# Attention scores of a head pair: 64-row TensorE tiles with unpadded queries in place of 128-row matmuls with zero-padded queries

## The chip, the cores and the metric

The kernel runs on the 8 cores of one Trainium2 chip, one batch element on each core. There is one launch, and the time is that of the slowest core in device microseconds (us). Lower is better.

## The reference, cut to what matters

For each of 8 batch elements (2048 tokens, 1024 channels, 16 heads of 64) a layer norm is followed by two branches that are added to the input. The feed-forward branch (quantised weights and activations, 4096 hidden units, depthwise convolution, SiLU) is not touched by the change. The attention branch is:

```python
xn = _layernorm(x, axis=-1)
q = (x @ wq_w.T + wq_b).reshape(B, T, H, Dh)      # x is xn here
k = (x @ wk_w.T + wk_b).reshape(B, T, H, Dh)
v = (x @ wv_w.T + wv_b).reshape(B, T, H, Dh)
scores = jnp.einsum('bthd,bshd->bhts', q, k) * scale
attn = jax.nn.softmax(scores, axis=-1)
out = jnp.einsum('bhts,bshd->bthd', attn, v).reshape(B, T, C)
return out @ wo_w.T + wo_b
```

The contraction of a score is over the 64 channels of one head.

## The kernel before, in words

**Two stages.** Attention fills the first 608 us or so of the span; the output projection, the feed-forward branch and the additions fill the rest. All engines run hand-written instruction streams that meet at semaphores.

**The steps of attention.** The 16 heads are taken as 8 pairs, since two heads of 64 channels fill the 128 partitions. A pair and a block of 512 queries make an iteration `it` (32 of them), and an iteration has 16 steps, one for each block of 128 keys: 512 steps in all. In a step `g`
- TensorE makes the scores of both heads (`scores`, lines 503 to 523): two matmuls of 128 keys by 512 queries, into the two halves of one of two 1024-column score buffers in PSUM (`psS`). Both take the same keys `kTv[:, ...]`, all 128 partitions, as the stationary operand. The queries `qz` have a 512-column copy for each head in which the other head's 64 partitions are zero, so that a 128-row contraction gives one head's scores.
- ScalarE takes the exponential of the 1024 columns (`exps`, line 423) into one of 5 buffers `probs`.
- TensorE multiplies the probabilities with the values (`pv`, lines 525 to 540): 8 matmuls of 65 columns, in which the 128x128 piece of `probs` is the stationary operand.

**The order on TensorE** is set by the loop of lines 552 to 560: for step `i` first `scores(i + 1)`, then some pieces of other work, then `pv(i - 1)`. `scores(g)` waits for the exponential of step `g - 2` (line 512), whose score buffer it overwrites; `pv(g)` waits for the exponential of step `g`.

**The pieces** are the projections of coming head pairs and the transposes: "k" and "q" jobs (8 matmuls of 512 columns each, lines 467 and 476), "v" jobs (8 of 256 columns, line 483), "t" and "x" jobs (4 transposes each, lines 489 and 495). A planner in the build (`place_jobs`, lines 190 to 223) puts them into steps by costs, due times and a cap on the work of a step; it uses `evac_steps`, the number of steps for which the PSUM bank (`psQ`, two of them) is taken as busy after a job. `evac_us` sets where VectorE's streaming work goes.

**VectorE** empties `psQ` after every job (`evac`, lines 598 to 637). For a "q" job one instruction (line 613) adds the bias, multiplies with the mask `hmask` and writes 1024 columns, the two padded copies. VectorE also normalises the attention output and streams the feed-forward weights and inputs through their quantisation (lines 662 to 719). GpSimd sets `hmask` with four memsets (line 332) ahead of its first DMA.

**Every matmul of this kernel** is on a 128*128 tile of TensorE. The first steps (up to step `HS` = 10) are mixed with layer norm and the first projections (lines 542 to 551).

The functions that the diff touches:

Of the kernel before, what the change touches and what calls it, by code (L numbers as in the profile page):

```python
# [9 lines left out]
F32 = mybir.dt.float32  # L10
BF16 = mybir.dt.bfloat16
# [12 lines left out]
NQB = T // QB  # L24
# [12 lines left out]
def _build():  # L37
# [22 lines left out]
    E = st.enter_context  # L60
# [27 lines left out]
    nmr = E(nc.sbuf_tensor("nmr", [128, 16], F32))  # L88
    mvar = E(nc.sbuf_tensor("mvar", [128, 2 * 16], F32))
    mvv = mvar.ap().rearrange("p (t k) -> p t k", k=2)  # L90
    hmask = E(nc.sbuf_tensor("hmask", [128, 2], F32))
    ln_w = E(nc.sbuf_tensor("ln_w", [128, 4 * 4], F32))
    shc = E(nc.sbuf_tensor("shc", [128, 16], F32))
    bst = E(nc.sbuf_tensor("bst", [128, 2 * 12], F32))
# [23 lines left out]
    qbuf = A(nc.sbuf_tensor("qbuf", [128, 2 * 1024], BF16))  # L118
    kT = A(nc.sbuf_tensor("kroll", [128, 2 * 2048], BF16))
    kTv = kT.ap().rearrange("p (s t) -> p s t", s=2)  # L120
    qz = A(nc.sbuf_tensor("qz", [128, 4 * 1024], BF16))
    v_sb = A(nc.sbuf_tensor("v_sb", [128, NT * H * 65], BF16))
    v_v = v_sb.ap().rearrange("p (t h d) -> p t h d", t=NT, h=H)
    probs = A(nc.sbuf_tensor("probs", [128, NP * 1024], BF16))
# [36 lines left out]
    for n in range(NT):  # L161
# [2 lines left out]
    strm_items += [("gap", 0)] + [("z", ch) for ch in range(NW)]  # L164
    part_us = {"w": [1.2], "x": [0.9, 1.2, 0.5, 1.8], "m": [0.3], "gap": [14.0],
               "z": [0.8, 0.8, 0.9]}
    evac_us = {"k": 0.75, "q": 1.2, "v": 0.5, "t": 0.75, "x": 0.65, "m": 1.0}
    norm_us = 1.3

    n_pieces = {"k": 8, "q": 8, "v": 8, "t": 1, "x": 1, "m": 1}  # L170
    last_piece = {k: n - 1 for k, n in n_pieces.items()}
    piece_cost = {"k": 1.0, "q": 1.0, "v": 0.55, "t": 0.3, "x": 0.3, "m": 0.5}
    evac_steps = {"k": 2, "q": 3, "v": 2, "t": 2, "x": 2, "m": 2}
    cap_full = [1.2, 2.4, 2.4, 0.6, 0.6] + [1.8] * 11
    cap_less = [1.0, 2.0, 2.0, 0.4, 0.4] + [1.2] * 11
    due = {}
# [150 lines left out]
    WQST = 16 * (NW // 4)  # L327

    def a_gload(g):
        for h in range(2):  # L330
            for m in range(2):
                g.memset(hmask[64 * m:64 * m + 64, h:h + 1],
                         1.0 if h == m else 0.0).then_inc(sem("hmask"), 1)
        g.wait_ge(sem("hmask"), 4)
        g.wait_ge(sem("x_l1"), 16)
        g.dma_start(out=wv_sb[:, 0:2048], in_=wv_d[0]).then_inc(sem("wv_l0"), 16)
        gv = [0]

        def dep(instr):
            instr.then_inc(sem("gv"), 1)  # L340
            gv[0] += 1
            g.wait_ge(sem("gv"), gv[0])

        def rsqrt(p):
            i0, i1 = LNG[p]
            cols = slice(i0, i1)
            ve, y, a, b = (ln_w[:, 4 * k:4 * k + i1 - i0] for k in range(4))
            g.wait_ge(sem("ln_v"), i1)
            dep(g.tensor_scalar(ve, mvv[:, cols, 1], EPS, None, OP.add))
            dep(g.tensor_scalar(y.bitcast(I32), ve.bitcast(I32), -0.5, RSEED, OP.mult, OP.add))  # L350
            for r in range(3):
                dep(g.tensor_tensor(a, y, y, OP.mult))
                dep(g.tensor_tensor(b, a, ve, OP.mult))
                dep(g.tensor_scalar(a, b, -0.5, 1.5, OP.mult, OP.add))
                if r < 2:
                    dep(g.tensor_tensor(y, y, a, OP.mult))
            dep(g.tensor_tensor(rstd[:, cols], y, a, OP.mult))
            dep(g.tensor_scalar(negm[:, cols], mvv[:, cols, 0], -1.0, None, OP.mult))
            g.tensor_tensor(nmr[:, cols], negm[:, cols], rstd[:, cols],
                            OP.mult).then_inc(sem("ln_s"), 1)  # L360

        for p in range(len(LNG)):
            rsqrt(p)
            if p == 1:
                g.dma_start(out=wqk[:, 1024:2048], in_=wk_d[0]).then_inc(sem("wk_l0"), 16)
                g.dma_start(out=wqk[:, 0:1024], in_=wq_d[0]).then_inc(sem("wq_l0"), 16)
            if p == 2:
                for dst, src in [(bvc[:], bv_d[:]), (cws[:], cw_d[:]), (cbc[:], cb_d[:]),
                                 (cwe[:], cwe_d[:]), (identf[:], idf_d[:]),
                                 (ones128[:], ones128_d[:])]:  # L370
                    g.dma_start(out=dst, in_=src).then_inc(sem("cst"), 16)
        g.wait_ge(sem("ln_x"), NT - 2)
        g.dma_start(out=wqk[:, 3072:4096], in_=wk_d[1]).then_inc(sem("wk_l1"), 16)
        g.dma_start(out=wqk[:, 2048:3072], in_=wq_d[1]).then_inc(sem("wq_l1"), 16)
        for n in range(1, 4):
            g.dma_start(out=wv_sb[:, n * 2048:(n + 1) * 2048], in_=wv_d[n]).then_inc(
                sem(f"wv_l{n}"), 16)
        for hp in range(2, NHP):
            o = (hp % 2) * 2048
            g.wait_ge(sem("pq_pe"), jidx[("k", hp - 2, 3)] + 1)  # L380
            g.wait_ge(sem("pq_pe"), jidx[("q", 4 * (hp - 2) + 3, 0)] + 1)
            g.dma_start(out=wqk[:, o + 1024:o + 2048], in_=wk_d[hp]).then_inc(  # L382
                sem(f"wk_l{hp % 2}"), 16)
            g.dma_start(out=wqk[:, o:o + 1024], in_=wq_d[hp]).then_inc(
                sem(f"wq_l{hp % 2}"), 16)
# [53 lines left out]
    def a_tensor(t):  # L439
# [63 lines left out]
        def scores(g):  # L503
            it, kc = divmod(g, NT)
            hp = it // NQB
            if 1 <= g < HS:
                t.wait_ge(sem("p_e"), g)
            elif g == HS:
                t.wait_ge(sem("ln_e"), 2 * NT)
                t.wait_ge(sem("p_e"), HS)  # L510
            elif g > HS:
                t.wait_ge(sem("p_e"), g - 1)
            b = 0 if g < HS else g % 2
            if kc == 0:
                t.wait_ge(sem("pq_ev"), jidx[("q", it, 0)] + 1)
            if it % NQB == 0 and kc % 4 == 0:
                t.wait_ge(sem("pq_ev"), jidx[("k", hp, kc // 4)] + 1)
            for hh in range(2):
                mm = t.matmul(psS[:, b * 1024 + hh * 512:b * 1024 + (hh + 1) * 512],  # L519
                              kTv[:, hp % 2, kc * 128:(kc + 1) * 128],  # L520
                              qz[:, (it % 4) * 1024 + hh * 512:(it % 4) * 1024 + (hh + 1) * 512],
                              start=True, stop=True)
            mm.then_inc(sem("p_s"), 1)

# [39 lines left out]
    def a_vector(v):  # L564
# [33 lines left out]
        def evac(job):  # L598
            kind, a, b = job
            ps = slot(job)  # L600
            v.wait_ge(sem("pq_pe"), jidx[job] + 1)
            if kind == "k":
                if a >= 2:
                    v.wait_ge(sem("p_s"), 64 * (a - 1))
                v.tensor_scalar(kTv[:, a % 2, b * 512:(b + 1) * 512], ps, bkc[:, a:a + 1], None,
                                OP.add).then_inc(sem("pq_ev"), 1)
            elif kind == "q":
                hp, o = a // NQB, (a % 4) * 1024
                if a >= 4:
                    v.wait_ge(sem("p_s"), NT * (a - 3))  # L610
                if a == 0:
                    v.wait_ge(sem("hmask"), 4)
                v.scalar_tensor_tensor(
                    qz[:, o:o + 1024].rearrange("p (h t) -> p h t", h=2),
                    ps.unsqueeze(1).to_broadcast([128, 2, 512]), bqc[:, hp:hp + 1],
                    hmask[:].unsqueeze(2).to_broadcast([128, 2, 512]),
                    OP.add, OP.mult).then_inc(sem("pq_ev"), 1)
            elif kind == "v":
                ev = v.tensor_scalar(v_v[:, a, 4 * b:4 * b + 4, 0:64],  # L619
                                ps[:, 0:256].rearrange("p (h d) -> p h d", h=4),  # L620
                                keep[:, a:a + 1], None, OP.mult)
                if b == 0:
                    v.tensor_copy(v_v[:, a, :, 64:65],
                                  keep[:, a:a + 1].unsqueeze(1).to_broadcast([128, H, 1])
                                  ).then_inc(sem("pq_ev"), 1)
                else:
                    ev.then_inc(sem("pq_ev"), 1)
            elif kind == "t":
                hp, qb = a // NQB, a % NQB
                v.tensor_scalar(ctxv[:, hp, qb * 512:(qb + 1) * 512], ps, bvc[:, hp:hp + 1], None,  # L630
                                OP.add).then_inc(sem("pq_ev"), 1)
            elif kind == "x":
                v.tensor_copy(xqTv[:, 4 * b:4 * b + 4, a * 128:(a + 1) * 128],  # L633
                              ps.rearrange("p (c t) -> p c t", c=4)).then_inc(sem("pq_ev"), 1)
            else:
                v.tensor_scalar(mw[:], ps[:, 0:2], 1.0 / (C * DF), 1e-5,
                                OP.mult, OP.max).then_inc(sem("pq_ev"), 1)
                v.wait_ge(sem("pq_ev"), jidx[job] + 1)
                v.reciprocal(sw[:], mw[:])
                v.tensor_scalar(cws[:], cws[:], mw[:, 0:1], None, OP.mult)  # L640
                v.tensor_scalar(cwe[:], cwe[:], mw[:, 0:1], None,
                                OP.mult).then_inc(sem("wmv"), 1)
# [703 lines left out]
```

## Time and profile before

| | us |
|---|---|
| median of 3 runs | 1143.16 (1141.48 to 1145.53) |
| the profiled execution: span of its slowest core (core 4) | 1140.7 |
| spans of the 8 cores in it | 1134.3 to 1140.7 |
| attention, from the span's start to the last step | about 608 |
| TensorE matmul busy, whole span | 1065.1 (93%) |
| ScalarE busy | 823.6 (72%) |
| VectorE busy | 860.1 (75%) |

The profile gives a span, from the first to the last instruction, and no other time for its execution; the span of 1140.7 us is 2.5 us under the median of the runs. A matmul's record is longer than the time for which it holds the next one back: records of consecutive matmuls overlap, so the busy time of TensorE says less than the distance between the starts.

### The profile page before, as it was taken

The page shows a single profiled execution, that of the slowest core. Times are in us where ns is not written, and L with a number is a line of the kernel's source. Part 1 is how long each engine was busy: PE and PEld are TensorE (multiplying, and loading weights), DVE is VectorE, ACT ScalarE, POOL GpSimd, SP SyncE. Part 2 cuts the span into 40 slices and gives each one's busy share as a digit, 9 for nine tenths or more (in the row PEclk, how much of TensorE's full clock was granted, in tenths as well). Part 3 has the DMA queues.
Part 4 walks back from the last instruction along what each step waited for, and adds up shares of the span by engine and source line. Part 5 has one row for each costly group of instructions (what it writes and reads, how often), then busy time and mean ns, then how long its engine had stood idle before and what let it go on. Part 6 is the DMA issues. An engine that isn't in the chain of part 4 may idle for free.

```text
span 1140.7 us, 28133 instructions; the slowest of 8 cores (1134.3 to 1140.7 us)
## 1 busy us (share of the span) xinstructions
PE 1065.1 (93%) x8975; PEld 585.8 (51%) x9138; DVE 860.1 (75%) x1311; ACT 823.6 (72%) x1142; POOL 239.2 (21%) x266
## 2 busy tenths in 40 slices
PE   2789999999999999999889999999999999999998
PEld 1456565565666666565555444434444444444443
DVE  6648888988858888888814777867777777778866
ACT  3789888888999999999996655566666666566200
POOL 3300000000000000000030223233333333332684
PEclk9899999999999999999999999999999999999999
DMA  8666557565626757756480544573444444443352
GB/s 223 196 129 175 180 177 198 184 185 185 187 52 173 204 161 179 206 173 192 146 190 31 168 153 158 164 252 112 148 148 148 149 148 148 149 148 112 111 185 93
DMA packets 84059, 183.05 MB, mean 160 GB/s; under 512 B 24816, under 2 KB 28944, under 8 KB 83920
## 3 DMA queue, kind: packets, MB, share of 16 engines
q1 hardware_dynamic: 79248, 172.52, 49.0%
q0 software_dynamic: 4240, 8.69, 5.1%
q8 instruction: 80, 1.31, 0.5%
q14 instruction: 59, 0.48, 0.2%
q10 hardware_dynamic: 432, 0.04, 0.0%
HBM read 164.44 MB, written 25.17 MB: 166 GB/s over the span
## 4 chain that ended last, share of the span: by engine, by line
PE 72%; ACT 11%; issue 6%; DVE 6%; DMA 3%; POOL 1%; SPq 0%; ACTq 0%; DVEq 0%; another core or an unknown queue 0%; POOLq 0%
PE psC L940 17%; PE psA L958 16%; PE psS L519 12%; ACT probs L423 10%; PE psV L536 7%; PE psA L926 5%; PE psQ L467 4%; PE psQ L483 4%; PE psQ L476 3%; PE psC L958 2%; DMA xhead<-x 1%; DVE wsum L665 1%; DVE amw L1105 1%; PE psS L451 1%; PE psQ L495 1%
## 5 line engine op out<-in xcount | busy, mean ns | idle before, releaser
L423 ACT ACTIVATE probs<-psS 128x1024 bf16<-128x1024 f32 x512 | 506.3, 1023 | 42.4 <-PE psS L519 27.0
L519 PE MATMUL psS<-qz,kroll 128*128 128x512 bf16 x919 | 281.6, 378 | 17.2 <-ACT probs L423 7.0
L940 PE MATMUL psC<-xqT,w1q_sb 128*128 128x512 bf16 x986 | 237.4, 379 | 2.0
L536 PEld LDWEIGHTS psV<-v_sb,probs 128*128 128x128 bf16 x4096 | 185.0, 97 | 80.3 <-issue 4.1
L958 PE MATMUL psA<-w2q_sb,hq 128*128 128x512 fp8e4 x896 | 214.0, 381 | 8.8 <-DVE hq L1131 6.3
L844 POOL TENSOR_TENSOR h_act<-h_act,shb_sb 128x512 f32<-128x512 f32 x128 | 165.5, 1298 | 226.2 <-DVE hq L1131 199.8
L536 PE MATMUL psV<-v_sb,probs 128*128 128x65 bf16 x4096 | 199.5, 193 | 3.0 <-DVE cn L654 1.9
L940 PEld LDWEIGHTS psC<-xqT,w1q_sb 128*128 128x128 fp8e4 x1024 | 98.7, 98 | 115.4 <-issue 1.0
L1089 DVE SCALAR_TENSOR_TENSOR u_sb<-psC,cws,u_sb 128x511 f32<-128x511 f32 x128 | 95.8, 749 | 79.3 <-ACT u_sb L869 58.0
L958 PEld LDWEIGHTS psA<-w2q_sb,hq 128*128 128x128 bf16 x896 | 87.2, 98 | 117.3 <-issue 15.4
L863 ACT ACTIVATE u_sb<-psC,edge,cws 128x1 f32<-128x1 f32 x96 | 33.8, 352 | 125.8 <-PE psC L940 125.8
L869 ACT ACTIVATE u_sb<-psC,cws 128x511 f32<-128x511 f32 (+1 forms) x128 | 87.3, 682 | 28.1 <-PE psX L950 28.1
L1092 DVE SCALAR_TENSOR_TENSOR u_sb<-psC,cws,u_sb 128x511 f32<-128x511 f32 x128 | 96.0, 750 | 13.3
L1131 DVE TENSOR_SCALAR hq<-h_act,meff,meffneg 128x512 bf16<-128x512 f32 x128 | 87.6, 691 | 21.0 <-POOL h_act L844 13.4
L886 ACT ACTIVATE h_act<-u_sb,cbc 128x512 f32<-128x512 f32 x128 | 92.2, 720 | 0.0
L519 PEld LDWEIGHTS psS<-qz,kroll 128*128 128x128 bf16 x1024 | 67.9, 98 | 36.5 <-issue 31.5
L483 PE MATMUL psQ<-wv_sb,xnT 128*128 128x256 bf16 x512 | 81.9, 275 | 1.6 <-ACT xnT L413 0.7
L382 POOL DMA_DIRECT2D wqk<-wk_t x6 | 3.2, 531 | 379.7 <-PE psQ L476 379.7
L467 PE MATMUL psQ<-xnT,wqk 128*128 128x512 bf16 x251 | 78.6, 385 | 3.1 <-DVE v_sb L619 2.5
L895 ACT ACTIVATE ab<-h_act 128x512 f32<-128x512 f32 x128 | 80.0, 626 | 0.1
L476 PE MATMUL psQ<-xnT,wqk 128*128 128x512 bf16 x247 | 78.2, 378 | 0.8 <-DVE xqT L633 0.4
L665 DVE TENSOR_REDUCE wsum<-strm 128x1 f32<-128x1024 f32 x64 | 76.2, 1210 | 1.6 <-DMA strm<-w_t 1.6
(106 smaller groups left out, 1026.6 us busy)
## 6 DMA issues: line engine op xcount, KB each, us to landing
strm<-w_t SPq DMA_DIRECT2D x128, 512.0 KB, 4.6
w2q_sb<-w2q_stage SPq DMA_DIRECT2D x112, 256.0 KB, 2.7
w1q_sb<-w1q_stage SPq DMA_DIRECT2D x64, 256.0 KB, 3.0
xhead<-x SPq DMA_DIRECT2D x16, 512.0 KB, 6.8
strm<-x SPq DMA_DIRECT2D x16, 512.0 KB, 5.1
xarea<-x SPq DMA_DIRECT2D x16, 512.0 KB, 6.2
res_stage<-xarea SPq DMA_DIRECT2D x16, 512.0 KB, 3.2
xarea<-res_stage SPq DMA_DIRECT2D x16, 512.0 KB, 5.7
```

The costliest lines, as they stand in the source:

```text
L423: s.activation(out=probs[:, (i % NP) * 1024:(i % NP + 1) * 1024], in_=psS[:, b * 1024:(b + 1) * 1024], func=AF.Exp, scale=0.125, bias=-B0) ...
L467: mm = t.matmul(ps, wqk[:, o:o + 128], xnTv[:, p, b * 512:(b + 1) * 512], start=(p == 0), stop=(p == 7))
L476: mm = t.matmul(ps, wqk[:, o:o + 128], xnTv[:, p, qb * 512:(qb + 1) * 512], start=(p == 0), stop=(p == 7))
L483: mm = t.matmul(ps[:, 0:256], xnTv[:, p, a * 128:(a + 1) * 128], wv_sb[:, b * 2048 + p * 256:b * 2048 + (p + 1) * 256], start=(p == 0), st ...
L519: mm = t.matmul(psS[:, b * 1024 + hh * 512:b * 1024 + (hh + 1) * 512], kTv[:, hp % 2, kc * 128:(kc + 1) * 128], qz[:, (it % 4) * 1024 + hh ...
L536: mm = t.matmul(psV[:, hh * 512 + qt * 65:hh * 512 + (qt + 1) * 65], probs[:, o:o + 128], v_v[:, kc, 2 * hp + hh, :], start=(kc == 0 and q ...
L844: g.tensor_tensor(h_unit(r), h_unit(r), shb_unit(r), OP.mult).then_inc(sem("f_qa"), 1)
L886: s.activation(out=h_act[:, o:o + 512], in_=u_sb[:, (g % 3) * 512:(g % 3 + 1) * 512], func=AF.Silu, bias=cbc[:, jc:jc + 1]).then_inc(sem(" ...
L940: mm = t.matmul(mbank(g), w1q_sb[:, o + cc * 256:o + cc * 256 + 128], xqTv[:, cc, tb * 512:tb * 512 + 512], start=(cc == 0), stop=(cc == N ...
L958: return t.matmul(gbank(k, j), hq[:, o:o + 128], w2q_sb[:, w:w + 512], start=(jc == 0), stop=(jc == NJC - 1))
L1089: v.scalar_tensor_tensor(ua[:, 1:512], ps[:, 0:511], cws[:, jc * 3:jc * 3 + 1], ua[:, 1:512], OP.mult, OP.add).then_inc(sem("f_o2"), 1)
L1092: v.scalar_tensor_tensor(ua[:, 0:511], ps[:, 1:512], cws[:, jc * 3 + 2:jc * 3 + 3], ua[:, 0:511], OP.mult, OP.add).then_inc(sem("f_cv"), 1)
```

## The change

The mask and the padded copies go. A "q" job's instruction adds the bias alone and writes 512 columns, both heads of the pair on their own 64 partitions. Each score matmul takes the 64 partitions of its head of both operands, so the first runs on rows 0 to 63 of the array and the second on rows 64 to 127. The planner's two costs of a "q" job become those of a "k" job.

```diff
-    hmask = E(nc.sbuf_tensor("hmask", [128, 2], F32))
...
-    qz = A(nc.sbuf_tensor("qz", [128, 4 * 1024], BF16))
+    qT = A(nc.sbuf_tensor("qT", [128, 4 * 512], BF16))
...
-    evac_us = {"k": 0.75, "q": 1.2, "v": 0.5, "t": 0.75, "x": 0.65, "m": 1.0}
+    evac_us = {"k": 0.75, "q": 0.75, "v": 0.5, "t": 0.75, "x": 0.65, "m": 1.0}
...
-    evac_steps = {"k": 2, "q": 3, "v": 2, "t": 2, "x": 2, "m": 2}
+    evac_steps = {"k": 2, "q": 2, "v": 2, "t": 2, "x": 2, "m": 2}
...
-        for h in range(2):
-            for m in range(2):
-                g.memset(hmask[64 * m:64 * m + 64, h:h + 1],
-                         1.0 if h == m else 0.0).then_inc(sem("hmask"), 1)
-        g.wait_ge(sem("hmask"), 4)
...
             for hh in range(2):
+                rows = slice(hh * 64, (hh + 1) * 64)
                 mm = t.matmul(psS[:, b * 1024 + hh * 512:b * 1024 + (hh + 1) * 512],
-                              kTv[:, hp % 2, kc * 128:(kc + 1) * 128],
-                              qz[:, (it % 4) * 1024 + hh * 512:(it % 4) * 1024 + (hh + 1) * 512],
+                              kTv[rows, hp % 2, kc * 128:(kc + 1) * 128],
+                              qT[rows, (it % 4) * 512:(it % 4 + 1) * 512],
                               start=True, stop=True)
...
-                hp, o = a // NQB, (a % 4) * 1024
+                hp, o = a // NQB, (a % 4) * 512
                 if a >= 4:
                     v.wait_ge(sem("p_s"), NT * (a - 3))
-                if a == 0:
-                    v.wait_ge(sem("hmask"), 4)
-                v.scalar_tensor_tensor(
-                    qz[:, o:o + 1024].rearrange("p (h t) -> p h t", h=2),
-                    ps.unsqueeze(1).to_broadcast([128, 2, 512]), bqc[:, hp:hp + 1],
-                    hmask[:].unsqueeze(2).to_broadcast([128, 2, 512]),
-                    OP.add, OP.mult).then_inc(sem("pq_ev"), 1)
+                v.tensor_scalar(qT[:, o:o + 512], ps, bqc[:, hp:hp + 1], None,
+                                OP.add).then_inc(sem("pq_ev"), 1)
```

## Rows read from the trace of the kernel before

**Rows 1.** Busy time by stretch: us, then engine busy (instructions), granted clock, DMA share, GB/s.

```profile
40.00:75.00 35.00, 29.33 (x287) 20.34 (x291) 15.21 (x39) 28.76 (x39) 6.61 (x25) 1.00 0.56 117
75.00:330.00 255.00, 244.46 (x2895) 154.93 (x2948) 215.23 (x312) 228.27 (x231) 4.24 (x8) 1.00 0.61 177
330.00:560.00 230.00, 223.57 (x2626) 139.14 (x2672) 191.16 (x291) 220.38 (x223) 2.12 (x4) 1.00 0.65 177
560.00:608.00 48.00, 40.12 (x508) 25.00 (x514) 11.90 (x21) 47.33 (x50) 11.52 (x11) 1.00 0.55 126
608.00:1141.00 533.00, 512.73 (x2576) 237.06 (x2620) 401.66 (x584) 282.45 (x581) 196.82 (x141) 1.00 0.45 146
```

**Rows 2.** ScalarE in order of time, from 560 us to the end of attention.

```profile
561.39 30.89 ACT L423 ACTIVATE probs<-psS 128x1024 bf16<-128x1024 f32 x32 [0.16 <-PE psS L519]
592.62 15.33 ACT L423 ACTIVATE probs<-psS 128x1024 bf16<-128x1024 f32 x16 [0.34 <-PE psV L536]
```

**Rows 3.** TensorE matmuls in order of time, around 302 us and around 327 us.

```profile
301.83 0.41 PE L536 MATMUL psV<-v_sb,probs 128*128 128x65 bf16 x8
302.07 0.59 PE L519 MATMUL psS<-qz,kroll 128*128 128x512 bf16 x2
302.50 0.49 PE L483 MATMUL psQ<-wv_sb,xnT 128*128 128x256 bf16 x3
302.83 0.41 PE L536 MATMUL psV<-v_sb,probs 128*128 128x65 bf16 x8
...
326.87 0.39 PE L495 MATMUL psQ<-identb_s,qbuf 128*128 128x128 bf16 x4
327.09 0.59 PE L467 MATMUL psQ<-xnT,wqk 128*128 128x512 bf16 x2
```

**Rows 4.** TensorE weight loads by line, from 75 to 330 us.

```profile
L536 PEld LDWEIGHTS psV<-v_sb,probs 128*128 128x128 bf16 x1840 | 83.7, 97 | 33.7 <-issue 3.0
L519 PEld LDWEIGHTS psS<-qz,kroll 128*128 128x128 bf16 x464 | 31.0, 98 | 10.5 <-issue 8.3
L483 PEld LDWEIGHTS psQ<-wv_sb,xnT 128*128 128x128 bf16 x230 | 21.7, 97 | 15.2 <-issue 0.7
L467 PEld LDWEIGHTS psQ<-xnT,wqk 128*128 128x128 bf16 x120 | 11.2, 97 | 15.8 <-issue 5.4
L476 PEld LDWEIGHTS psQ<-xnT,wqk 128*128 128x128 bf16 x112 | 10.3, 98 | 10.7 <-issue 1.6
L495 PEld LDWEIGHTS psQ<-identb_s,qbuf 128*128 128x128 bf16 x128 | 9.0, 97 | 10.5 <-issue 5.8
L489 PEld LDWEIGHTS psQ<-identb_s,cn 128*128 128x128 bf16 x52 | 3.8, 97 | 3.6 <-issue 1.4
```

**Rows 5.** The same view from 330 to 560 us.

```profile
L536 PEld LDWEIGHTS psV<-v_sb,probs 128*128 128x128 bf16 x1782 | 80.5, 97 | 36.2 <-issue 0.3
L519 PEld LDWEIGHTS psS<-qz,kroll 128*128 128x128 bf16 x446 | 29.0, 98 | 14.4 <-issue 12.1
L483 PEld LDWEIGHTS psQ<-wv_sb,xnT 128*128 128x128 bf16 x160 | 15.1, 97 | 10.9
L476 PEld LDWEIGHTS psQ<-xnT,wqk 128*128 128x128 bf16 x120 | 11.5, 96 | 13.8
L467 PEld LDWEIGHTS psQ<-xnT,wqk 128*128 128x128 bf16 x104 | 9.7, 96 | 12.0 <-issue 2.0
L489 PEld LDWEIGHTS psQ<-identb_s,cn 128*128 128x128 bf16 x60 | 4.6, 97 | 3.6 <-issue 0.2
```

**Rows 6.** Who waited for whom, whole span: us in total, times, longest.

```profile
ACT probs L423 <- PE psS L519: 27.0, 58, 2.5
PE psS L519 <- ACT probs L423: 7.0, 23, 0.8
...
PE psQ L467 <- DVE v_sb L619: 2.5, 4, 1.0
```

**Rows 7.** TensorE matmuls by line, whole span: busy, mean ns, idle before.

```profile
L519 PE MATMUL psS<-qz,kroll 128*128 128x512 bf16 x919 | 281.6, 378 | 17.2 <-ACT probs L423 7.0 <-issue 2.7
L536 PE MATMUL psV<-v_sb,probs 128*128 128x65 bf16 x4096 | 199.5, 193 | 3.0 <-DVE cn L654 1.9 <-ACT probs L423 0.5
```

**Rows 8.** Weight loads in order of time, around 302 us.

```profile
302.04 0.13 PEld L519 LDWEIGHTS psS<-qz,kroll 128*128 128x128 bf16 x2
```

**Rows 9.** VectorE's emptying of "q" and of "k" jobs, whole span.

```profile
L613 DVE SCALAR_TENSOR_TENSOR qz<-psQ,bqc,hmask 128x1024 bf16<-128x1024 f32 x32 | 41.0, 1282 | 22.7 <-PE psQ L476 21.9 <-remote 0.7
L605 DVE TENSOR_SCALAR kroll<-psQ,bkc 128x512 bf16<-128x512 f32 x32 | 24.0, 749 | 20.0 <-PE psQ L467 19.3 <-remote 0.6
```

**Rows 10.** GpSimd in order of time, the first 10 us.

```profile
1.06 0.54 POOL L332 MEMSET hmask<- 64x1 f32 x4 [0.37 <-POOLq L38]
9.51 0.72 POOL L336 DMA_DIRECT2D wv_sb<-wv_t  x1 [7.92 <-DMA xhead<-x]
```

## The prediction

> **What bounds the kernel now.** I read the stretches first. From 75 us to the end of attention, 608 us, the granted clock is 1.00 (2.4 GHz) throughout, and no engine is idle for long: matmuls cover 96% of the first stretch, ScalarE 90% of it and 96% of the second [rows 1]. Busy time can't say which of the two is the limit, so I take each one's floor from starts.
>
> ScalarE's floor is one exponential after another: 32 in 30.89 us and 16 in 15.33 us, 0.962 us a step [rows 2]. TensorE's price is the distance between starts. Two score matmuls hold it for 302.50 - 302.07 = 0.43 us, so 0.216 each; three of 256 columns for 0.33, so 0.11 each; eight of pv for 302.07 - 301.83 = 0.24, so 0.031 each; four transposes for 0.22, 0.055 each [rows 3]. The weight loads count the matmuls, since each matmul has one. First stretch, 232 steps (464 score matmuls): (464 + 120 + 112) x 0.216 + 230 x 0.11 + 1840 x 0.031 + 180 x 0.055 = 150.3 + 25.3 + 57.0 + 9.9 = 242.5 us of 255 [rows 4]. That is 1.045 us of TensorE in a step of 1.10. Second stretch, 223 steps: 670 x 0.216 + 160 x 0.11 + 1782 x 0.031 + 60 x 0.055 = 144.7 + 17.6 + 55.2 + 3.3 = 220.8 us of 230, so 0.99 in a step of 1.031 [rows 5]. In the last 48 steps there is nearly only 0.43 + 0.25 = 0.68, and the step is ScalarE's 0.962 or so [rows 2].
>
> So TensorE sets the pace in the first stretch, is a little ahead of ScalarE's floor in the second, and is not the limit in the last. The waits agree: ScalarE waited 27.0 us for scores, 58 times, and TensorE only 7.0 us for ScalarE [rows 6]. Whatever the change does to TensorE's time per step goes nearly one to one into 455 of the 512 steps, when it is a loss; a gain stops at 0.962.
>
> **Part 1, the score pair.** Two matmuls that take 0.43 us one after the other could run beside each other, on different rows. Then the second is held back only by its weight load. Two of those take 0.13 us of record where one takes 0.098 [rows 4, 8], so some 0.03 us, which is also the distance of pv's weight and matmul pairs. The pair costs 0.216 + 0.031 = 0.247 and the step is relieved of 0.43 - 0.247 = 0.186 us. The trace has no pair of this kind; the bounds are 0.216 (fully beside each other) and 0 (one after the other all the same).
>
> The Trainium skill, "TensorE: Matmul & The Clock Gate", Part 3, has four row tiles of 32 run 3.07 times as fast as one after the other and puts some 4 ns between their starts; by that the relief would be 0.21 us. No row here shows tiles side by side.
>
> **Part 2, the change of tile shape.** All matmuls of the kernel are now of one shape, 128*128. After the change the score pair is of another, and it stands between pieces or pv in every step: two changes of shape per step, 1024 in all. No row shows such a change. What it costs is the main unknown. Below: nothing, since scores follow pv and pieces follow scores with no gap now [rows 3]; nothing speaks for a gain. Above: the array is emptied before the other shape enters, and then weights are loaded in the open. The emptying is bounded by the tail of a matmul's record over its distance: 378 - 216 = 162 ns for 512 columns and 193 - 31 = 162 ns for 65 columns [rows 3, 7]. The same tail for both says that it is the way through, not the columns. The open weight load is at most 98 ns [rows 4]. So a change costs between 0 and 0.26 us, and a step between 0 and 0.52. I take 0.162 for each, 0.324 for a step: the nearest row to "wait until the one before is out" is that tail, and weights may be loaded within it.
>
> Why something and not nothing: weights are loaded now beside the running matmul, for the same 128 rows; two 64-row halves that hold other weights can't take over rows that a 128-row matmul still uses. The Trainium skill, "TensorEngine Tiling (Array Packing)", Key Properties, says that changing the tiling mode, "not just tile", drains the TensorE, and gives no duration. Without that rule I would give the free change more weight; the trace can't confirm it.
>
> **The sum.** Net per step -0.186 + 0.324 = +0.138 us of TensorE.
> - First stretch: 232 x 0.138 = +32 us.
> - Second: TensorE goes from 0.99 to 1.13 a step. The step is 1.031 now, of which 0.04 is waiting; half of that stays, so 1.15 less 1.031, but some steps had slack against ScalarE: 0.11 x 223 = +24 us.
> - Last 48 steps: 0.68 + 0.138 = 0.82, still under 0.962: 0. TensorE's idle time and ScalarE cover it; without the cover it would be 48 x 0.138 = 7 us.
> - Before 75 us there are 512 - 232 - 223 - 48 = 9 pairs: +1 us.
>
> **Part 3, VectorE.** A "q" job's instruction becomes the shape and operation of a "k" job's: 1282 to 749 ns, 32 times, 17 us less busy [rows 9]. It lies beside TensorE: VectorE is 84% and 83% busy in the two stretches and its longest-running wait on TensorE's side in attention is 2.5 us [rows 1, 6]. I cost it at -2 us, for the few times that a bank comes free sooner. If TensorE got fast it would matter more, see below. The planner's lower costs (2 steps in place of 3, 0.75 in place of 1.2) let a piece start one step sooner and move streaming work by a few steps; same work, 0. Its caps on pieces per step stay.
>
> **Part 4, GpSimd's memsets** end at 1.6 us, and the DMA behind them waits until 9.5 us for another load [rows 10]: 0. VectorE's wait for them goes; it is long met. No DMA is added or moved. The feed-forward stage starts later or sooner by what attention takes, and is the same.
>
> In all +32 + 24 + 1 - 2 = +55 us against a span of 1140.7: 1196, and the same on the median of 1143.2 gives **1198 us**, 4.8% slower.
>
> **Rivals.**
> - **Free change, ScalarE takes over (the other side).** If the change of shape costs under some 0.07 us, TensorE needs 0.86 to 1.0 us in a step and ScalarE's floor is reached nearly everywhere. First stretch 255 - 232 x 0.962 = -32, second 230 - 223 x 0.962 = -15, last -1, the early pairs -2: at most -50 us, 1093. But VectorE had 215 us of work in the first stretch [rows 1] and 14 or so q jobs there save 0.53 each: 208 of 223 us, 93%. It empties the two banks that the pieces need, so I give 10 back: 1103 us. For it: nothing in the trace shows a cost. Against it: nothing in the trace has ever changed shape. The sign turns where two changes cost the relief, 0.186 us, so at 0.093 us each.
> - **Dear change, or tiles that don't overlap.** With 0.26 us each: net +0.334 a step, +77 in the first stretch, (0.99 + 0.334 - 1.031) x 223 = +65 in the second, +3 in the rest: 1288 us. With 0.162 each and the pair still taking 0.43: +0.324, nearly the same. Against: it needs both bad ends.
> - **The change doesn't do what it says.** The pair runs one after the other, and the change of shape is free: TensorE as before, VectorE 17 us less busy beside it: 1141 us, no change. Near it in time are the cases in which relief and price cancel.
> - **A lower clock.** More rows do real work. But the feed-forward stage, from 608 us, has dense operands, and its granted clock is 1.00 as well [rows 1]; too little for a case of its own.
>
> **How the numbers follow.** The forecast (0.115 to 0.21 us for a change, which by the same sum is +14 to +100 us, so 1155 to 1243) has 0.45; the free change (1093 to 1125) 0.34; the dear end 0.12; no effect or cancelling 0.09, of which 0.06 is within 0.3% (3.4 us, about what a measurement of this kernel can tell from no change), the rest split. Faster 0.36, same 0.06, slower 0.58. The range from 1098 to 1245 leaves out the dear end (0.12) and the lowest part of the free case; it is wide because the two main cases lie on both sides. The forecast's own is 1155 to 1243.
>
> **What would show each step.** Right: in the row of score matmuls a 64-row shape, starts of a pair some 30 ns apart, and a hole of 0.15 us or so before the first of the pair and before the next 128-row matmul; weight loads of the pair no longer beside the pv before them; more ScalarE waiting for scores than 27.0 us; steps of 1.24 us in the first stretch, 0.96 in the last 48. Wrong, to the fast side: no holes, ScalarE with one exponential after another from 100 us on, waits of TensorE for ScalarE far over 7.0 us, and waits of pieces for VectorE. Wrong, to no change: starts 0.216 us apart within a pair. The forecast is wrong if a change of shape costs under 0.093 us.

## The result, and the profile of the changed kernel

The changed kernel takes **1129.62 us** (median of 4 runs, 1127.22 to 1133.02) against 1142.62 us for the kernel before in runs beside it: ratio 0.9887, 95% interval 0.9872 to 0.9903. It is 1.1% faster, some 13 us. The forecast was 1198 us, 4.8% slower, with a range of 1098 to 1245: the side was wrong. The free change, 1103 us, was wrong as well; the result lies between the two cases, close to where relief and price cancel. It is inside the wide range only because that range spans both cases; the forecast's own, 1155 to 1243, missed it. In some executions a whole die has a lower granted clock, whatever the kernel: the ratios leave these out, the medians quoted for the experiments don't.

The busy time by stretch, with the same columns and the two long stretches of [rows 1]:

```profile
75.00:330.00 255.00, 249.97 (x3020) 146.54 (x3020) 210.52 (x317) 232.47 (x237) 4.26 (x8) 1.00 0.62 179
330.00:560.00 230.00, 226.68 (x2753) 129.00 (x2751) 189.47 (x298) 222.44 (x231) 7.19 (x12) 1.00 0.71 181
```

In the same 255 us ScalarE ran 237 instructions, nearly all exponentials, where it ran 231, and in the 230 us after them 231 where it ran 223. So a step went from 1.10 to 1.08 us and from 1.03 to 1.00 on the mean. No large bottleneck went away.

Next, TensorE matmuls in order of time around 302 us, to lay beside [rows 3]:

```profile
301.68 0.41 PE L531 MATMUL psV<-v_sb,probs 128*128 128x65 bf16 x8
302.02 0.39 PE L514 MATMUL psS<-qT,kroll 64*128 64x512 bf16 x2
302.34 0.28 PE L477 MATMUL psQ<-wv_sb,xnT 128*128 128x256 bf16 x1
302.46 0.41 PE L531 MATMUL psV<-v_sb,probs 128*128 128x65 bf16 x8
```

What TensorE's work costs is read from the starts. **The pair overlaps**: two records of 385 ns make a union of 0.39 us (before: 0.59 us), and the second starts 3 ns after the first, by the median over attention (before: 216 ns). **A change of shape costs 0.10 us**: from pv to scores it is 302.02 - 301.68 = 0.34, before 0.24; from the pair to the next matmul 302.34 - 302.02 = 0.32, and one matmul of 512 columns held the next back by 0.216. Over attention up to the last 48 steps the medians of the distance between starts are: last matmul of pv to first score matmul 127 ns (between two of pv: 29), second score matmul to the next piece 319 ns (before: 215), projection to score 312 ns (215 between projections). So 97 ns to go in (127 less the 30 ns from pv to scores before, or 312 less 215) and 103 ns to go out.

The weight loads around the same time show what is lost at a change. Compare [rows 8], where the score weights begin 30 ns before their matmul, beside running ones:

```profile
301.57 0.39 PEld L531 LDWEIGHTS psV<-v_sb,probs 128*128 128x128 bf16 x8
302.02 0.10 PEld L514 LDWEIGHTS psS<-qT,kroll 64*128 64x128 bf16 x2
302.34 0.10 PEld L477 LDWEIGHTS psQ<-wv_sb,xnT 128*128 128x128 bf16 x1 [0.23 <-issue]
```

The loads at 302.02 and at 302.34 are drawn at the start of their matmul and no longer ahead of it, and the weight path stood idle for 0.23 us before the second; pv's load at 301.57 is ahead of its matmul, as ever. The Trainium skill's rule that a change of tiling mode drains the TensorE ("TensorEngine Tiling (Array Packing)", Key Properties) agrees with a hole at each change, 0.10 us here. The some 4 ns that the Trainium skill puts between the starts of row tiles ("TensorE: Matmul & The Clock Gate", Part 3) agree with the 3 ns here; its 3.07 times for four tiles no run here shows.

So a step costs TensorE 0.322 + 0.097 = 0.419 us for the pair and both changes, where it cost 0.430. The net gain is 11 ns. Most of it goes again: the distance from one projection matmul to the next has a median of 226 ns in place of 215 (in experiment 7, where a 128-row matmul stands between the pair and the pieces, it is 215 again; I have no cause for it).

The starts also tell work from waiting. For each kind of neighbours I took a distance up to 20 ns over its tenth percentile as TensorE's own time, and what a longer one has over that as waiting. This is the mean of the six cores of each run whose matmul records are complete, in us, from exponential 18 to 250 and from 250 to 463 (about the two long stretches of [rows 1]):

| us | own, first | scores wait | pieces and pv wait | own, second | scores wait | pieces and pv wait |
|---|---|---|---|---|---|---|
| before | 242.6 | 2.2 | 9.6 | 210.3 | 9.6 | 0.0 |
| changed | 241.9 | 0.5 | 5.5 | 209.5 | 3.7 | 0.3 |
| tiles alone (1) | 241.4 | 0.3 | 11.6 | 209.6 | 3.7 | 0.3 |
| VectorE alone (2) | 242.6 | 2.3 | 6.4 | 210.3 | 9.7 | 0.0 |
| tiny 128-row matmul more (6) | 247.3 | 0.3 | 4.6 | 214.7 | 3.0 | 0.2 |
| the same, in the loop (7) | 247.8 | 0.7 | 4.2 | 215.0 | 4.1 | 0.5 |

TensorE's own time fell by 0.8 us in each part, 1.6 of the 13. All else is waiting that went, and the experiments are about which.

The groups of the page that answer to [rows 6, 7, 9], with busy time, mean, and idle time before:

```profile
L417 ACT ACTIVATE probs<-psS 128x1024 bf16<-128x1024 f32 x512 | 497.6, 1032 | 33.6 <-PE psS L514 20.8
L531 PE MATMUL psV<-v_sb,probs 128*128 128x65 bf16 x4096 | 200.3, 194 | 1.3 <-ACT probs L417 0.7
L514 PE MATMUL psS<-qT,kroll 64*128 64x512 bf16 x1024 | 199.6, 385 | 11.0 <-ACT probs L417 9.9
```

ScalarE waits less for scores (20.8 us against 27.0). The page's 9.9 us of TensorE waiting for ScalarE against 7.0 before must not be read as more waiting: such a row counts only what is left of a wait behind the 162 ns tail of the record before it, and now counts part of the hole of a change of shape as well. By the starts the scores wait less, 4.2 us against 11.8 over the two parts. TensorE's busy time is of no use either: the 0.10 us holes are covered by the tails of the records, and the page puts TensorE at 94% where it had 93%. VectorE's q instruction, from the trace's groups by line, did what was said of it (1282 to 747 ns):

```profile
L606 DVE TENSOR_SCALAR qT<-psQ,bqc 128x512 bf16<-128x512 f32 x32 | 23.9, 747 | 19.8 <-PE psQ L470 19.8
```

**Where the time came from.** For all runs I worked out one table from the starts of ScalarE's exponentials in the traces, as a mean over the 8 cores: from exponential 18 to 250, from 250 to 463, from 463 to 511 (these are about the three stretches of [rows 1] from 75 to 608 us), and from the last to the end of the span.

| us | 18 to 250 | 250 to 463 | 463 to 511 | after the last |
|---|---|---|---|---|
| before | 254.8 | 220.1 | 46.7 | 531.8 |
| changed | 248.1 | 213.6 | 45.3 | 533.5 |
| tiles alone | 253.7 | 213.7 | 45.3 | 531.8 |
| VectorE alone | 251.5 | 220.1 | 46.7 | 532.2 |
| tiles and VectorE, old planner costs | 249.6 | 213.6 | 45.5 | 533.1 |
| both on rows 0 to 63 | 291.4 | 255.7 | 64.5 | 533.9 |
| tiny 64-row matmul more | 290.9 | 253.4 | 49.0 | 531.8 |
| tiny 128-row matmul more | 252.6 | 217.9 | 46.0 | 532.8 |
| the same, in the loop | 253.0 | 219.7 | 47.1 | 532.6 |

These parts of attention are 14.6 us shorter together, 6.7 in the first, 6.5 in the second, 1.4 in the last; what follows is 1.7 us longer.

The experiments weigh three theories. L: the second score matmul ends 0.20 us sooner, which shortens the loop from an exponential over the scores that may then overwrite its buffer to the next exponential. V: VectorE's shorter q instruction frees PSUM banks sooner. P: the planner's new costs.

### The profile page after: what moved, and what is told of

Same layout as the page of the kernel before. It is cut to its first block, busy times and chain, and to the rows that moved or that the text cites. A ratio compares the mean times of both kernels' runs of the same rounds, so it can differ in the third digit from the quotient of the medians.

```text
span 1131.1 us, 28290 instructions; the slowest of 8 cores (1121.6 to 1131.1 us)
## 1 busy us (share of the span) xinstructions
PE 1063.6 (94%) x9138; PEld 556.8 (49%) x9138; DVE 849.5 (75%) x1311; ACT 814.9 (72%) x1142; POOL 239.5 (21%) x262
## 4 chain that ended last, share of the span: by engine, by line
PE 77%; ACT 9%; DVE 5%; issue 5%; DMA 2%; POOL 1%; SPq 0%; ACTq 0%; DVEq 0%; POOLq 0%
PE psC L930 17%; PE psA L948 16%; PE psS L514 10%; ACT probs L417 8%; PE psV L531 8%; PE psQ L477 5%; PE psQ L461 5%; PE psA L916 5%; PE psQ L470 5%; PE psC L948 2%; DMA xhead<-x 1%; DVE amw L1095 1%; PE psQ L489 1%; PE psS L445 1%; PE psQ L483 1%
## 5 line engine op out<-in xcount | busy, mean ns | idle before, releaser
L417 ACT ACTIVATE probs<-psS 128x1024 bf16<-128x1024 f32 x512 | 497.6, 1032 | 33.6 <-PE psS L514 20.8
L930 PE MATMUL psC<-xqT,w1q_sb 128*128 128x512 bf16 x1024 | 241.0, 379 | 0.0
L531 PEld LDWEIGHTS psV<-v_sb,probs 128*128 128x128 bf16 x4096 | 179.6, 97 | 63.3 <-issue 17.8
L514 PE MATMUL psS<-qT,kroll 64*128 64x512 bf16 x1024 | 199.6, 385 | 11.0 <-ACT probs L417 9.9
L477 PE MATMUL psQ<-wv_sb,xnT 128*128 128x256 bf16 x512 | 86.2, 281 | 3.7 <-DVE v_sb L613 1.9
L470 PE MATMUL psQ<-xnT,wqk 128*128 128x512 bf16 x256 | 83.3, 385 | 0.1
L514 PEld LDWEIGHTS psS<-qT,kroll 64*128 64x128 bf16 x1024 | 51.1, 92 | 63.1 <-issue 42.1
L461 PE MATMUL psQ<-xnT,wqk 128*128 128x512 bf16 x256 | 80.0, 391 | 0.2 <-DVE xqT L623 0.2
L1095 DVE TENSOR_TENSOR amw<-amw,ab 128x1024 f32<-128x1024 f32 x60 | 79.8, 1329 | 0.0
```

The lines of the kernel that those rows point to most:

```text
L417: s.activation(out=probs[:, (i % NP) * 1024:(i % NP + 1) * 1024], in_=psS[:, b * 1024:(b + 1) * 1024], func=AF.Exp, scale=0.125, bias=-B0) ...
L461: mm = t.matmul(ps, wqk[:, o:o + 128], xnTv[:, p, b * 512:(b + 1) * 512], start=(p == 0), stop=(p == 7))
L470: mm = t.matmul(ps, wqk[:, o:o + 128], xnTv[:, p, qb * 512:(qb + 1) * 512], start=(p == 0), stop=(p == 7))
L477: mm = t.matmul(ps[:, 0:256], xnTv[:, p, a * 128:(a + 1) * 128], wv_sb[:, b * 2048 + p * 256:b * 2048 + (p + 1) * 256], start=(p == 0), st ...
L531: mm = t.matmul(psV[:, hh * 512 + qt * 65:hh * 512 + (qt + 1) * 65], probs[:, o:o + 128], v_v[:, kc, 2 * hp + hh, :], start=(kc == 0 and q ...
L930: mm = t.matmul(mbank(g), w1q_sb[:, o + cc * 256:o + cc * 256 + 128], xqTv[:, cc, tb * 512:tb * 512 + 512], start=(cc == 0), stop=(cc == N ...
```

## The experiments

**1. Tiles alone.** The kernel before, with row slices of the padded queries:

```diff
+                rows = slice(hh * 64, (hh + 1) * 64)
-                              kTv[:, hp % 2, kc * 128:(kc + 1) * 128],
-                              qz[:, (it % 4) * 1024 + hh * 512:(it % 4) * 1024 + (hh + 1) * 512],
+                              kTv[rows, hp % 2, kc * 128:(kc + 1) * 128],
+                              qz[rows, (it % 4) * 1024 + hh * 512:(it % 4) * 1024 + (hh + 1) * 512],
```

> The kernel before with one edit: the score matmuls take the 64 partitions of their head (of the same zero-padded queries). VectorE, mask and planner as before. Theory L (loop): a pair and its two changes of shape cost TensorE nearly what two full matmuls cost (0.322 + 0.097 against 0.430 us by the starts in the two traces, 11 ns a step less), and the gain is that the second score matmul ends 0.2 us sooner, so that the loop exponential - scores - exponential over two buffers is shorter (0.92 in place of 0.955 us a step where nothing else limits). Then this edit alone gives most of the 13 us: 1130 to 1134 us, ratio 0.990 to 0.993. Theory V (VectorE): the gain is the 17 us of VectorE's work that went and the banks that come free sooner; then this gives only the 11 ns a step, 5 us at most: 1138 to 1142. Theory P (planner): as V.

Measured: 1133.96 against 1141.58 us, ratio 0.9921 (0.9901 to 0.9941). That is 9 of the 13 us, as theory L had it. The table says where: 6.4 us in the second part and 1.4 in the last, and only 1.1 in the first. In the second part TensorE's own time gives 0.7 us, and the waits of the scores fall from 9.6 to 3.7 us; about 4.8 of these 5.9 lie at scores that start within 0.2 us behind the end of an exponential (7.0 us before, 2.1 now). That is the loop. In the first part the scores had only 2.2 us of waiting to lose, and what they and TensorE's own time gave, the waits of pieces and pv, most of them for VectorE, took back (9.6 to 11.6 us). The longest of them, from 84 to 332 us, beside the 2.5 us of [rows 6]:

```profile
PE psQ L467 <- DVE v_sb L620: 3.1, 4, 1.1
```

**2. VectorE alone.** The changed kernel with `kTv[:, ...]` and `qT[:, ...]` in the score matmuls and the planner's old costs.

> The changed kernel with the score matmuls put back on all 128 rows (of unpadded queries, so that each score is the sum of two heads: the separation of the heads is left out) and the planner's two costs as before. VectorE's short q instruction stays. Theory L: no tile effect, so 1140 to 1143 us, ratio 0.998 to 1.0. Theory V: most of the gain, 1131 to 1134 us. Theory P: no effect, 1143.

Measured: 1140.09 us, ratio 0.9984 (0.9970 to 0.9998), which is barely clear of no change. As L had it in the total. All of it lies in the first part, 3.2 us, where the tiles gave nearly nothing: there the waits of pieces and pv fall from 9.6 to 6.4 us and nothing else moves. ScalarE's wait for scores, in the view of who waited for whom, is shorter than the 27.0 us of [rows 6] without any tile:

```profile
ACT probs L417 <- PE psS L513: 21.4, 52, 2.5
```

**3. The planner's costs put back** to 1.2 us and 3 steps in the changed kernel.

> The changed kernel with the planner's two costs of a q job put back to 1.2 us and 3 steps. Theories L and V: as the changed kernel, 1128 to 1132 us. Theory P: the gain goes, 1138 us or more.

Measured: 1132.28 us, ratio 0.9900 (0.9873 to 0.9927). The interval holds the changed kernel's ratio, so the planner is not the cause. In the table the first part is 1.5 us longer than in the changed kernel; it may be worth a microsecond or two, which the runs don't tell from nothing. In the first part -1.1 for the tiles, -3.2 for VectorE, -1.5 for the planner are 5.8 of 6.7.

**4. Both on the same rows.** `rows = slice(0, 64)` for both matmuls of a pair.

> The changed kernel with both matmuls of a pair on rows 0 to 63 (the second head's scores are replaced by the first's): two changes of shape per step as in the changed kernel, no overlap within a pair. If the starts in the trace are real (pair 3 ns apart now, 0.215 us apart here), each step costs TensorE 0.21 us more: 455 x 0.21 = 96, so 1215 to 1230 us, and the holes of 0.1 us at the changes of shape stay as they are. Rival: the starts within a pair are only drawn together and the array takes them in turn anyway; then no change, 1130 us. Rival from the prediction (changes of shape of 0.16 us): the price of a change read here would be 0.16 us.

Measured: 1236.22 us, ratio 1.0827 (1.0804 to 1.0850). Around 302 us:

```profile
301.02 0.41 PE L531 MATMUL psV<-v_sb,probs 128*128 128x65 bf16 x8
301.36 0.60 PE L514 MATMUL psS<-qT,kroll 64*128 64x512 bf16 x2
```

The pair's union is 0.60 us in place of 0.39 (starts 226 ns apart in place of 3), and the hole ahead of it is the same (0.34 from pv's start). The overlap is real: losing it costs 43 us in the first part, 0.19 a step. The total is above the 1215 to 1230 us expected because the last part took 64.5 us for 48 steps; that is told in the last section.

**5. and 6. Two more changes of shape, and their twin without.** In `pv`, ahead of the first matmul, with `:` in place of `0:64` in the twin:

```diff
+                if hh == 0:
+                    t.matmul(psV[:, 300:304], kTv[0:64, hp % 2, kc * 128:(kc + 1) * 128],
+                             qT[0:64, (it % 4) * 512:(it % 4) * 512 + 4],
+                             start=True, stop=True, skip_group_check=True)
```

> The changed kernel with one tiny matmul more per step, on rows 0 to 63 and 4 columns wide, into columns of PSUM that nothing reads, placed ahead of pv's first matmul: where pieces of other work lie between scores and pv (445 or so of 512 steps) that is two changes of shape more. If a change costs 0.10 us as the starts say: 0.2 us per step where TensorE is the limit, in the first stretch nearly all of it and in the second most, 85 to 100 us, so 1215 to 1230 us. The last 48 steps, with no pieces between, should hardly move. Rival: the holes in the changed kernel's trace are the price of 64-row matmuls and not of the change of shape; then this costs as much as its 128-row twin, 1130 to 1142 us.

> The twin of the run before: the same tiny matmul on all 128 rows, so no change of shape more. It costs TensorE about 0.03 us per step, which makes a step dearer for TensorE than in the kernel before (by 0.02 us). Theory L (the loop exponential - scores - exponential is shorter): light steps still gain, so 1136 to 1142 us, no worse than the kernel before. Without the loop, by TensorE's price and VectorE alone: 1148 us or more.

The extra matmul starts a sum of its own in the bank in which pv gathers its sums, and both kernels compute another attention output than they should, the same in both: they serve to compare times and for nothing else.

Measured: 1215.42 us with 64 rows, ratio 1.0628 (1.0610 to 1.0646); 1138.00 us with 128 rows, ratio 0.9956 (0.9940 to 0.9971). The difference of 77 us is that of the shape alone. Over the first part it is 290.9 - 252.6 = 38 us in 232 steps, 0.17 a step. By the median starts the tiny matmul is reached 0.205 us after the last 256-column piece (0.109 in the twin) and pv 0.107 us after it (0.028 in the twin), so 0.096 to go in and 0.079 to go out, 0.175 together:

```profile
301.55 0.61 PE L461 MATMUL psQ<-xnT,wqk 128*128 128x512 bf16 x2
302.09 0.17 PE L530 MATMUL psV<-qT,kroll 64*128 64x4 bf16 x1
302.20 0.42 PE L535 MATMUL psV<-v_sb,probs 128*128 128x65 bf16 x8
```

A 64-row matmul of 4 columns costs nearly as much at its edges as a pair of 512 (0.175 against 0.200 us): the price is that of the change, and hardly of the columns. Where no piece stands between the pair and the tiny 64-row matmul, its start comes 0.224 us after the pair's, with no hole; the 128-row twin's comes after 0.319. So it isn't a price of 64-row matmuls. The twin costs TensorE 9.1 us more over the two parts than the kernel before does (247.3 + 214.7 against 242.6 + 210.3), and it is still faster than the kernel before, by 5 us. VectorE explains 1.5 to 3 of these. The rest is waiting of the scores that went (11.8 to 3.3 us), as theory L has it.

**7. The loop made longer.** The tiny 128-row matmul behind the pair, releasing the exponential:

```diff
+            mm = t.matmul(psS[:, b * 1024:b * 1024 + 4], kTv[:, hp % 2, kc * 128:(kc + 1) * 128],
+                          qT[:, (it % 4) * 512:(it % 4) * 512 + 4], start=True, stop=True)
             mm.then_inc(sem("p_s"), 1)
```

> The same tiny 128-row matmul as in the run before, but right behind the score pair, writing 4 of its columns (the first 4 queries of the first head get the sum of both heads), and it gives the signal that releases the exponential. TensorE's price is that of the run before; the exponential is released 0.1 to 0.15 us later. Theory L: slower than the run before by about half of that in every step that the loop limits, 8 to 15 us, and the last 48 steps are again as long as in the kernel before (46.7 against 45.3 us). If the loop is not the mechanism: the same as the run before, within 2 us.

Measured: 1141.82 us, ratio 0.9994 (0.9980 to 1.0007), against 0.9956 (0.9940 to 0.9971) for its twin in the same set of runs: 3.8 us slower, and the intervals don't touch. Around 583 us:

```profile
582.85 0.39 PE L514 MATMUL psS<-qT,kroll 64*128 64x512 bf16 x2
583.17 0.18 PE L518 MATMUL psS<-qT,kroll 128*128 128x4 bf16 x1
```

The release comes at 583.35 in place of 583.24, 0.11 us later. TensorE's own time is nearly that of the twin (0.5 and 0.3 us more). The second part is 1.8 us longer than the twin's, of which 1.1 is waiting of the scores (3.0 to 4.1 us); the first is 0.4 longer, no more than TensorE's own time explains.

The last part is 47.1 us, the twin's 46.0. That it comes near the 46.7 us of the kernel before, as expected, is chance. In the last part the steps shorter than 1 us take 0.917 us here, 0.914 in the twin, 0.910 in the changed kernel and 0.955 before. What is longer are a few long steps, part of them because the granted clock fell for a moment on more cores (last section): the one core without a fall took 45.2 us, the three such of the twin 44.5 to 44.6. So the sign is that of theory L, and the size, 3.3 us over the three parts, of which some 2 are left for the loop, is far below my 8 to 15: it is weak support. The waits in experiment 1 and the 9.1 us in experiment 6 weigh more.

## Why the prediction was wrong, point by point

- **The price of a change of shape: the term that failed.** I took 0.162 us each, the tail of a matmul's record over its distance; measured 0.097 and 0.103, 0.200 a step in place of 0.324. The tail of the record was the same 162 ns for 512 and for 65 columns, and I read it as time until the array is free. It is not: the next shape enters 0.10 us after the last would have let a matmul of its own shape in. The mechanism (a wait at each change, weights no longer loaded ahead, a turn at about 0.1 us each) was right. The measured price, 0.100 us each, lies above the turning point of 0.093 that I named and the kernel is faster all the same, since that point rests on the relief of 0.186; with the measured relief it is 0.105. That a loss goes nearly one to one into the steps was right: 0.175 us a step in experiment 5 made 38 us in 232 steps.
- **The relief: a little too small.** I took 0.186 for the pair, held back by weight loads 31 ns apart. The starts are 3 ns apart, so it is 0.211. With both terms right the net is -0.211 + 0.200 = -0.011 us a step, and the sum would have come out near no change: at most 5 us from TensorE's price (1.6 as measured), 2 from VectorE.
- **ScalarE's floor: wrong in kind, and the reason why the kernel is 13 us faster and not 4.** I read 0.962 us off [rows 2] as one exponential after another. It was not ScalarE's own floor. I took [rows 6] as agreement, TensorE waiting only 7.0 us for ScalarE; by the starts the scores waited 11.8 us in the two long parts alone. The chain of work that ended last, around 573 us in the kernel before, with TensorE's rows in order of time behind it:

```profile
573.01 0.89 ACT probs L423
...
574.00 0.82 ACT probs L423
...
574.93 0.89 ACT probs L423
...
575.92 0.93 ACT probs L423
```

```profile
573.26 0.59 PE L519 MATMUL psS<-qz,kroll 128*128 128x512 bf16 x2
...
574.18 0.59 PE L519 MATMUL psS<-qz,kroll 128*128 128x512 bf16 x2
```

  The exponentials start 0.99, 0.93 and 0.99 us apart, and so, in turn, through nearly all of the last 48 steps. The pair that starts at 573.26 ends at 573.85, and an exponential starts 0.15 us later, at 574.00; the pair of 574.18 ends at 574.77, and one starts at 574.93. There are two score buffers, so scores wait for the exponential of two steps before, and the loop is: exponential 1.024, 0.144 to the pair (median), pair 0.594, 0.152 to the next exponential in that buffer (median), 1.914 us for two steps or 0.957 a step. The steps of the last part that are shorter than 1 us measure 0.955. The same two views of the changed kernel:

```profile
572.66 0.81 ACT probs L417
...
573.58 0.81 ACT probs L417
...
574.50 0.81 ACT probs L417
```

```profile
572.12 0.39 PE L514 MATMUL psS<-qT,kroll 64*128 64x512 bf16 x2 [0.17 <-ACT probs L417]
...
573.03 0.39 PE L514 MATMUL psS<-qT,kroll 64*128 64x512 bf16 x2 [0.15 <-ACT probs L417]
```

  Now the distance is 0.92 us each time. The pair's 0.39 in place of 0.59 takes up to 0.10 a step out of the loop, and the exponential itself sets the step: the shortest distance anywhere is 0.920 us in the kernel before and 0.903 in the changed one, and most of the light steps of the latter are at 0.90 to 0.92. I had counted the pair only as time of TensorE, and not as a link between two exponentials. That is where the larger part of the gain is: 8 of the 9 us of the tiles lie behind step 250, where TensorE has less work in a step and its scores had waited.
- **VectorE**: forecast -2 us, measured alone -1.5 (0.9984), with 3.2 in the first part. Right in size, and in kind: I had called it a matter of banks that come free sooner, and the waits of pieces and pv, 9.6 us before, fall by 3.2 in experiment 2, as much as the first part gains.
- **Planner** 0 and **GpSimd** 0: within what the runs can tell.
- **The last 48 steps**: forecast unchanged, since TensorE would stay below 0.962; they gained 1.4 us, and 2.3 on cores whose clock did not fall.
- **The clock**: I gave a lower clock no case. It did fall for moments on most cores (last section), which cost about 1 us of attention on the mean.
- **Rivals.** The free change needed under 0.07 us and did not come. Cancelling prices were the nearest case for TensorE, with 0.09 of the chance together with no effect; its 1141 us left out what the shorter pair does for the loop.

Still open: no run moves the moment of release alone by the whole 0.20 us, so the size of the loop's share rests on the waits in the traces. Why the projections are 226 ns apart behind a pair is not known. Of the 1.7 us by which the part after attention is longer in the changed kernel's profile, about 1 is what the more frequent falls of the clock cost (last section); for the rest I have no cause.

## What to carry to other kernels

Row tiles are worth their overlap less 0.1 us for each change of tile shape: a pair of 512-column matmuls between 128-row work gains 0.21 us and pays 0.20, so throughput is to be had only with more small-contraction matmuls between two changes (not tried here). Before you price a shorter operation by its engine's time, follow the buffer it fills: with two buffers, consumer, producer and two signal delays form a loop, and steps that look as if the consumer set their pace can be set by the loop. A matmul record's tail is not the time that the array needs to take up another shape.

## What the runs showed of the hardware that was not expected

**The clock fell in the light steps of kernels with tiles.** In experiment 4 the granted clock was 1.00 (2.4 GHz) through the long stretches, and some way into the last 48 steps it went to 0.50 (1.2 GHz) on all eight cores and stayed there to the end of attention. On the slowest core:

```profile
380.00:640.00 260.00, 254.71 (x2546) 123.42 (x2578) 183.21 (x287) 220.43 (x217) 2.33 (x4) 1.00 0.57 158
650.00:655.00 5.00, 4.44 (x44) 1.81 (x42) 0.96 (x3) 4.92 (x6) 0.00 (x0) 1.00 1.04 219
660.00:665.00 5.00, 5.00 (x40) 2.15 (x37) 0.75 (x1) 3.09 (x4) 3.61 (x2) 0.50 1.03 256
```

TensorE ran score pairs and pv with short holes before it fell, busy for 4.44 of 5 us. At 0.50 the pair takes 1.03 us in place of 0.60, and ScalarE waits 0.50 us in each step; the 48 steps took 64.5 us, about 18 more than in the kernel before. In experiment 5 the mean clock of the last stretch was 0.86 on the slowest core, and the last part took 49.0 us on the mean.

The changed kernel has it too, and a look at the slowest core alone misses it. There, on core 5, the same stretch is at 1.00 throughout:

```profile
546.00:592.00 46.00, 38.07 (x518) 21.61 (x515) 13.07 (x24) 45.84 (x51) 11.67 (x11) 1.00 0.61 141
```

On core 0 the clock falls for a moment near 580 us:

```profile
545.00:590.00 45.00, 37.42 (x490) 21.41 (x492) 11.20 (x21) 43.90 (x48) 11.68 (x11) 0.96 0.60 132
578.00:582.00 4.00, 3.63 (x40) 2.26 (x41) 0.00 (x0) 3.18 (x4) 0.00 (x0) 0.57 0.10 37
```

Six of its eight cores have one such fall in the last 48 steps and took 45.6 us for them; the two without took 44.4. A fall there costs 1.3 us. In the profiled executions every kernel with 64-row tiles has such falls in the last 48 steps, on four to eight cores, and neither of the two kernels without tiles has one. What makes the clock fall is not shown. After attention all kernels have some: two cores of the kernel before and four of the changed one, where core 5 has two, takes 538.9 us for this part and is the slowest. Without a fall this part takes 531.2 us before and 531.8 changed, with one 533.5 and 534.1.
